# First layer opened by halves with two-bank maxima, and a first head's maxima taken from differences of scores

**Profile.** The page is one execution under the profiler, slowest core; times in us unless marked ns, Lnnn a source line. Parts: engine busy times, 40 slices in busy tenths (PEclk is TensorE's granted clock), DMA queues, the critical chain, the costliest instruction groups (busy, mean ns, idle before and its releaser), DMA issues.

```text
span 1397.5 us, 19682 instructions
## 1 busy us (share of the span) xinstructions
PE 1348.3 (96%) x6195; PEld 773.9 (55%) x6195; DVE 1013.2 (73%) x1422; ACT 808.5 (58%) x1614; POOL 965.3 (69%) x561
## 2 busy tenths in 40 slices
PE   5989999877999999999999999999999999999998
PEld 3877776523455455545554555554555555555864
DVE  8986665698887677767776776686867666676765
ACT  3458887422566666556655655565666555555731
POOL 5001112342889999999999999999999999998210
PEclk8999999975999999999999999999999999999999
DMA  6640000220000200020020010002001100000200
GB/s 164 203 149 18 17 18 11 51 46 2 1 1 1 51 9 0 19 42 1 1 52 9 1 38 22 1 0 52 8 1 32 24 1 0 9 1 24 87 1 15
DMA packets 77882, 41.38 MB, mean 30 GB/s; under 512 B 63821, under 2 KB 69598, under 8 KB 77510
## 3 DMA queue, kind: packets, MB, share of 16 engines
q1 hardware_dynamic: 77798, 40.28, 11.3%
HBM read 26.53 MB, written 13.74 MB: 29 GB/s over the span
## 4 chain that ended last, share of the span: by engine, by line
PE 88%; DVE 10%; issue 1%; ACT 1%; ACTq 0%; DVEq 0%
PE ps L1540 26%; PE ps L1527 15%; PE ps L1528 14%; PE ps L1487 9%; DVE chunk_max L915 4%; DVE chunk_max L1045 3%; PE ps L1474 3%; PE ps L1732 2%; PE ps L1347 2%; PE ps L1348 2%; PE ps L1349 2%; PE ps L1336 2%; PE ps L1338 2%; PE ps L1337 2%; PE ps L1713 1%; PE ps L1714 1%
## 5 line engine op out<-in xcount | busy, mean ns | idle before, releaser
L607 POOL TENSOR_TENSOR psums<-psums,probs 126x1024 f32<-126x1024 f32 (+1 forms) x392 | 821.0, 2094 | 66.4 <-ACT probs L806 11.6
L1045 DVE TENSOR_REDUCE chunk_max<-ps 128x2 f32<-128x1008 f32 (+1 forms) x416 | 473.2, 1183 | 157.2 <-PE ps L1487 156.8
L806 ACT ACTIVATE probs<-ps 126x512 f32<-126x512 f32 (+1 forms) x816 | 413.2, 623 | 268.3 <-PE ps L1528 257.0
L1540 PE MATMUL ps<-probs,v_mem 126*64 126x512 f32 (+1 forms) x1632 | 389.8, 598 | 0.0
L1527 PE MATMUL ps<-q_heads,ring 128*126 128x512 f32 (+1 forms) x816 | 335.4, 411 | 0.5
L1528 PE MATMUL ps<-q_low,ring 128*126 128x512 f32 (+1 forms) x816 | 322.3, 395 | 0.0
L1540 PEld LDWEIGHTS ps<-probs,v_mem 126*64 126x64 f32 (+1 forms) x1632 | 111.6, 136 | 173.4 <-issue 123.0
L1527 PEld LDWEIGHTS ps<-q_heads,ring 128*126 128x126 f32 (+1 forms) x816 | 152.0, 186 | 81.2 <-issue 44.3
L750 ACT CAST ring<-ps 64x252 fp32r<-64x252 f32 (+1 forms) x356 | 128.3, 360 | 117.3 <-PE ps L1474 114.2
L1108 DVE TENSOR_TENSOR xn<-xn,probs 126x512 f32<-126x512 f32 x126 | 178.8, 1419 | 21.9 <-ACT probs L806 16.4
L1487 PE MATMUL ps<-ring,q_heads 64*128 64x504 f32 (+1 forms) x416 | 164.2, 470 | 13.5 <-DVE chunk_max L1045 10.7
(11 more groups left out here) (230 smaller groups left out, 1364.7 us busy)
## 6 DMA issues: line engine op xcount, KB each, us to landing
v_scratch<-v_stage SPq DMA_DIRECT2D x51, 252.0 KB
v_mem<-v_scratch SPq DMA_DIRECT2D x8, 1606.5 KB
ctx_mem<-in_ctx_t SPq DMA_DIRECT2D x3, 803.2 KB, 9.0
vslot<-in_ctx_rows SPq DMA_DIRECT2D x51, 47.2 KB
xn<-rden_scratch SPq DMA_DIRECT2D x14, 128.0 KB
pair_w<-in_f_pairs SPq DMA_DIRECT2D x1, 1351.0 KB, 10.8
pair_w<-in_f_pairs SPq DMA_DIRECT2D x1, 965.0 KB, 7.7
pair_w<-in_f_pairs SPq DMA_DIRECT2D x1, 579.0 KB, 4.4
```

What stands on the lines that cost most here:

```text
L607: pool.tensor_tensor(sums[0:r, 0:width], sums[0:r, 0:width], probs[0:r, n % PROBS, 0:width], ALU.add).then_inc(c_sum, 1)
L806: act.activation(probs[0:r, n % PROBS, cols(half)], ps[0:r, score_bank(t, half), :], ACT.Exp, scale=float(HD) ** -0.5).then_inc(c_exped, 1)
L1045: dve.tensor_reduce(chunk_max[:, h % 2, i:i + 2, c], ps[:, banks[0]:banks[1] + 1, 0:group_tiles(c) * KT], AX, ALU.max).then_inc(c_reduced, 1)
L1540: ins = pe.matmul(ps[half * HD:(half + 1) * HD, B_ACC, :], v_tiles[0:r, h % 2, t, :], probs[0:r, n % PROBS, cols(half)], start=(t == 0), s ...
```

**Timings so far.**

| what | number |
|---|---|
| time, median of 3 runs | 1399.79 us (1399.04 to 1400.19) |
| the profiled execution: time, span | 1399.33 us, 1397.5 us |
| PE busy | 1348.3 us (96%) |
| DVE busy | 1013.2 us (73%) |
| ACT busy | 808.5 us (58%) |
| POOL busy | 965.3 us (69%) |
| chain that ended last | PE 88%, DVE 10% |
| of it, DVE maxima of the first layer (L915) | 4% |
| of it, DVE maxima of the second layer (L1045) | 3% |

**Reference program.**

```python
x = x + _L0_xattn_ref(_layernorm(x), ctx_768, Wq, bq, Wk, bk, Wv, bv)       # one head of width 128
x = x + _L0_ffn_ref(_layernorm(x), ...)                                     # 8 experts, the top one
x = x + _L1_xattn_ref(_layernorm(x), ctx_768, Wq, Wk, Wv, Wo, bo)           # 8 heads of width 64
x = x + _L1_ffn_ref(_layernorm(x), ...)                                     # 32 experts, top 4, and a shared one
# attention: softmax(q k^T * scale, axis=-1) v
```

**Change tried.** First layer: the row of ones is written by VectorE and GpSimd, half each; TensorE runs 30 products on ones ahead and small ones between the transposes; queries are projected, evicted and scored by halves; the negated identity is made during the layer norm; the low parts of the context and of the value weights move from VectorE to GpSimd, and the raw queries are kept in SBUF for GpSimd. A maximum reads two banks. The values' products begin one chunk later, the last three stand behind the maxima, and the accumulators' clearing behind the shift.

Second layer, first head: for two groups a and b of scores, TensorE makes a - b (with negated queries, accumulated in a bank), ScalarE takes relu(a - b) to SBUF, TensorE makes b, and VectorE adds the two and takes the maximum in one operation. 24 such steps cover 12 groups; the 13th goes as before in 4 steps. Keys are projected after the steps in `KEYS_AT`.

```diff
+KEYS_AT = (3, 6, 8, 10, 13, 15, 18, 20, 22, 24)
+QUERIES_FIRST = (16, 21)
...
 # VectorE, first layer
-            dve.memset(f32(keys_hl[CD:CD + 1, :, 0, :]), 1.0).then_inc(a_ones, 1)
+            dve.memset(f32(keys_hl[CD:CD + 1, 0:ONES_AT, 0, :]), 1.0).then_inc(a_ones, 1)
...
             for g in range(CHUNKS):
-                for i in range(TT):
-                    dve.wait_ge(max_scored, TT * g + i + 1)
-                    dve.tensor_reduce(chunk_max0[:, i, g:g + 1], ps[:, i % 4, 0:CK], AX,
+                for i in range(0, TT, 2):
+                    dve.wait_ge(max_scored, TT * g + i + 2)
+                    dve.tensor_reduce(chunk_max0[:, i:i + 2, g], ps[:, i % 4:i % 4 + 2, 0:CK], AX,
                                       ALU.max).then_inc(max_reduced, 1)
...
 # TensorE, first layer
+            pe.wait_ge(consts, 1)
+            for _ in range(30):
+                pe.matmul(ps[:, 5, 0:P], ones[:, :], ones[:, :], start=True, stop=True)
             pe.wait_ge(in_id, 16)
-            turn(0, xn, 0)
-            turned(0)
+            turn_idling(0, xn, 0, 5)
...
             for half in range(2):
+                pe.wait_ge(a_qsb, half + 1)
                 pe.matmul(ps[0:CD + 1, 6 + half, :], wkt0[:, :], q0_t[:, cols(half)], start=True, stop=True).then_inc(a_q, 1)
...
+                    pair = (TT * g + i) // 2
+                    if i % 2 == 0 and pair >= 2:
+                        pe.wait_ge(max_reduced, pair - 1)
                     pe.matmul(ps[:, i % 4, 0:CK], q_max[0:CD + 1, tile_cols(i)],
                               keys_hl[0:CD + 1, g * CH:g * CH + CH, 0, :], start=True, stop=True).then_inc(max_scored, 1)
...
+                    if g and i in (1, 3, 5):
+                        values0((g - 1) * CH + i // 2)
+            for n in (TILES - 3, TILES - 2):
+                values0(n)
...
 # ScalarE, second layer
+            for n in range(FIRST_STEPS):
+                if n < TWO_STEPS:
+                    first = FIRST_PAIRS[2 * n % 3][0]
+                    act.wait_ge(c_max, 4 * n + 2)
+                    if n >= 2:
+                        act.wait_ge(c_reduced, 2 * n - 2)
+                    act.activation(beyond[:, n % 2], ps[:, first:first + 2, 0:GT * KT], ACT.Relu).then_inc(c_over, 1)
+                if n in KEYS_AT:
+                    k_first(EARLY[2] + KEYS_AT.index(n))
...
 # VectorE, second layer
+                    dve.wait_ge(c_over, n + 1)
+                    for half in range(2):
+                        extra = beyond[:, n % 2, half, :]
+                        dve.tensor_tensor_reduce(out=extra, in0=ps[:, FIRST_PAIRS[(2 * n + 1) % 3][half], 0:GT * KT], in1=extra,
+                                                 scale=1.0, scalar=LOWEST, op0=ALU.add, op1=ALU.max,
+                                                 accum_out=chunk_max[:, 0, i + half, c:c + 1]).then_inc(c_reduced, 1)
+
+            for half in range(2):
+                dve.wait_ge(c_qhi, half + 1)
+                dve.tensor_scalar(q_neg[:, cols(half)], ps[:, FIRST_PAIRS[2][half], :], -1.0, None, ALU.mult).then_inc(c_neg, 1)
             for half in range(2):
                 q_lo(0, half, FIRST_PAIRS[2][half])
...
 # TensorE, second layer
+            def first_products(c, i, banks, q_rows, start, stop):
+                pe.wait_ge(c_khi, c + 1)
+                for half, q in enumerate(q_rows):
+                    rows = slice(half * HD, (half + 1) * HD)
+                    ins = pe.matmul(ps[:, banks[half], 0:group_tiles(c) * KT], q[rows, tile_cols(i + half)],
+                                    ring[rows, c % RING, 0:group_tiles(c), 0, :], start=start, stop=stop)
...
+                    if n >= 2:
+                        pe.wait_ge(c_reduced, 2 * n - 2)
+                    first_products(c, i, banks, first_q, True, False)
+                    if n < 2 * STEPS:
+                        pe.wait_ge(c_neg, 1 + i // STEPS)
+                    first_products(c + 1, i, banks, (q_neg, q_neg), False, True)
+                    if n:
+                        pe.wait_ge(c_over, n)
+                    first_products(c + 1, i, FIRST_PAIRS[(2 * n + 1) % 3], first_q, True, True)
```

More of the change, by code:

```diff
@@ L24 @@
 CHUNKS = TILES // CH
+ONES_AT, CLO_FIRST = TILES // 2, 2 * CH
 CK = CH * KT
@@ L59 @@
 FIRST_PAIRS, FIRST_KP = ((0, 1), (2, 3), (6, 7)), 4
+GT = 4
+GROUPS_H = -(-TILES // GT)
+STEPS = TT // 2
+TWO_STEPS = GROUPS_H // 2 * STEPS
+FIRST_STEPS = TWO_STEPS + STEPS
+KEYS_AT = (3, 6, 8, 10, 13, 15, 18, 20, 22, 24)
+QUERIES_FIRST = (16, 21)
+LOWEST = -3.0e38
 EARLY = (3, 3, 5)
@@ L240, in build_program @@
         scored, exped = sems("scored", 2 * CH), sems("exped", 2 * CH)
[L242 removed]
+        shifted = sem("shifted")
         a_q, a_qsb, a_qhi, a_qlo, a_rows, a_chi, a_clo, a_wvs, a_qcopy, a_acczero, a_o, a_out, a_rsum, a_x = (
@@ L260, in build_program @@
             sem(f"c_{n}") for n in ("qproj", "qhi", "qlo", "qlow", "kp", "khi", "kfull"))
-        a_ones, a_clo_late = sem("a_ones"), sem("a_clo_late")
+        a_ones = sem("a_ones")
         c_klo_first, c_klo = sem("c_klo_first"), sem("c_klo")
@@ L270, in build_program @@
         c_kept, c_turn = sem("c_kept"), sem("c_turn")
+        c_neg, c_over = sem("c_neg"), sem("c_over")
         a_lo, a_padd = sems("a_lo", CH), sems("a_padd", CH)
@@ L345, in build_program @@
         q_all, q_shift = q_all2[:, 0, :], q_shift2[:, 0, :]
+        q_raw = probs0[0:CD, 0, :]
         p_hi, p_lo = q_all2[0:KT, 1, :], q_shift2[0:KT, 1, :]
@@ L361, in build_program @@
         psums_v = spread_sums[0:KT]
+        beyond = probs[:, 2:6, 0:GT * KT].rearrange("p (s b) k -> p s b k", s=2)
+        q_neg = q_heads[:, 2, :]
         k_full = probs[HD:P, 0:2, 0:GT * KT].rearrange("p b (n k) -> p b n k", k=KT)
@@ L394, in cols, with context_lo @@
             return slice(half * HALF, (half + 1) * HALF)
-        def context_lo(eng, q, done):
-            part = slice(q * CHUNKS, (q + 1) * CHUNKS)
-            eng.wait_ge(a_chi, q + 1)
+        def context_lo(eng, first, end, done):
+            part = slice(first, end)
+            eng.wait_ge(a_chi, (end - 1) // CHUNKS + 1)
             eng.tensor_tensor(keys_hl[0:CD, part, 1, :], ctx_f.rearrange("p (n k) -> p n k", k=KT)[:, part, :],
@@ L419, in _ @@
                 sp.dma_start(ctx_f[:, part], ctx_t[:, part]).then_inc(in_ctx[q], 16)
-            sp.dma_start(wv1_f, c_wv_in).then_inc(in_wv, 16)
+                if q == 0:
+                    sp.dma_start(wv1_f, c_wv_in).then_inc(in_wv, 16)
             for dst, src in ((w1_in, f0_w1), (sc0, f0_scale), (bi0, f0_bias), (wgt, f0_wgt), (b1_0, f0_b1),
@@ L506, in _ @@
             pool.memset(eps2_col[:, :], EPS * EPS).then_inc(consts, 1)
+            pool.wait_ge(consts, 4)
+            pool.memset(f32(keys_hl[CD:CD + 1, ONES_AT:TILES, 0, :]), 1.0).then_inc(a_rows, 1)
+            pool.wait_ge(a_rows, 1)
             pool.memset(vslot[:, :, CD:CD + 1], 1.0).then_inc(a_rows, 1)
-            pool.wait_ge(a_rows, 1)
+            pool.wait_ge(a_rows, 2)
             pool.memset(f32(q_pad[CD:CD + 1, :]), PAD_SCORE).then_inc(a_rows, 1)
-            pool.wait_ge(a_rows, 2)
+            pool.wait_ge(a_rows, 3)
             pool.memset(wv0[:, D:D + 1], 0.0).then_inc(a_rows, 1)
-            pool.wait_ge(a_rows, 3)
+            pool.wait_ge(a_rows, 4)
             pool.memset(wv0[CD:CD + 1, D:D + 1], 1.0).then_inc(a_rows, 1)
[L514 to L519, removed]
+            pool.wait_ge(ln_out, TT)
+            context_lo(pool, 0, CLO_FIRST, a_clo)
+            pool.wait_ge(a_wvs, 1)
+            pool.wait_ge(a_clo, 1)
+            pool.tensor_tensor(wv1_lo[0:CD, :], wv1_f, f32(wv1_hi[0:CD, :]), ALU.subtract).then_inc(a_wvs, 1)
+            pool.wait_ge(a_wvs, 2)
+            context_lo(pool, CLO_FIRST, CHUNKS, a_clo)
+            for q in range(1, CH):
+                pool.wait_ge(a_clo, q + 1)
+                context_lo(pool, q * CHUNKS, (q + 1) * CHUNKS, a_clo)
+            pool.wait_ge(a_clo, CH + 1)
+            pool.wait_ge(a_qhi, 2)
             pool.tensor_copy(q_shift[0:CD, :], f32(q_max[0:CD, :])).then_inc(a_qcopy, 1)
@@ L522, in _ @@
             pool.tensor_copy(q_pad[0:CD, :], f32(q_max[0:CD, :])).then_inc(a_qcopy, 1)
+            pool.wait_ge(a_qcopy, 2)
+            pool.wait_ge(a_qlo, 1)
+            pool.tensor_tensor(q_all[0:CD, :], q_raw, f32(q_max[0:CD, :]), ALU.subtract).then_inc(a_qlo, 1)
             pool.memset(f32(keys_hl[CD:P, :, 1, :]), 0.0).then_inc(a_rows, 1)
-            pool.wait_ge(a_rows, 5)
+            pool.wait_ge(a_rows, 6)
             pool.memset(f32(keys_hl[CD:CD + 1, TILES - 1, 1, PAD_AT:KT]), 1.0).then_inc(a_rows, 1)
-            pool.wait_ge(a_qcopy, 2)
+            pool.wait_ge(a_qlo, 2)
             with pool.Fori(0, CHUNKS) as g:
@@ L645, in _, with context_hi @@
             std_of(0)
-            for q in range(CH):
+            turned(0, xn_t)
+            def context_hi(q):
                 part = slice(q * CHUNKS, (q + 1) * CHUNKS)
@@ L650, in _ @@
```

(142 more changed lines are left out.)

8 lines of the change are left out of this document (2 added, 6 removed).

**After the run.** Change in run time: -1.0%.

The changed kernel takes 1386.09 us, median of 4 runs (1385.04 to 1386.59), against 1399.99 us before (1399.04 to 1402.61, 4 runs): a ratio of 0.9897, 95% interval 0.988 to 0.9914. That is 13.9 us saved; 21 were forecast, with a range of 1371 to 1389. The profiled execution took 1386.59 us with a span of 1384.8 us.

The account below looks back on a forecast made before the run. VectorE's maxima were taken to set the time in both changed stages. From 1399.8 us, 15 saved in the first layer's opening and 6 in the second layer's first head gave 1379 us, range 1371 to 1389.

Parts of the forecast that it names:

- the opening: First layer: splitting the row, negating early, queries by halves and later values' products save about 15 us, maxima ending near 76 for 91.4.
- the head: Second layer's first head: the 58 us of maxima become about 52, 6 us saved.
- The start: First layer: with the opening's edits the maxima should start near 15 us.
- 136 maxima at about 440 ns each: First layer: after a start near 15 us, 136 maxima at about 440 ns end near 76 us instead of 91.4.
- The mechanism: First head: a bank pair cycles through difference, ScalarE pass, second product and VectorE in turn, 1.6 to 1.9 us per step.
- The mis-sized term: First head before the change: its maxima were put at 58 us, to become about 52.
- The way to a loss: Clock stays low, 24 steps take 2.8 us each, keys 1.5 more, opening gives nothing: about 1410 us; slower had chance 0.04.
- 0.74 from plain subtractions: First head: each new step needs two 512-wide VectorE operations, put at 1.48 us for two like them.

**Why the prediction was right in its total and wrong in its parts.**

- **The measured outcome.** The kernel went from 1399.99 to 1386.09 us, 13.9 us faster, for two reasons of about one size. The first layer's maxima start 8.3 us earlier (16.90 us for 25.19), of which 6.8 us reach the first exponential (97.3 to 90.5). The first head of the second layer takes 52.9 us, from the copy of its query rows to its row maximum, where it took 62.2, since VectorE passes over half as many scores for 24 of its steps. With the first layer's part alone the kernel took 1392.26 us and that head took 62.2 us again.
- **The total and luck.** Of the 21 us forecast, the opening fell 8.2 short, the head gave 3.3 more, and 3.4 went again further on, which leaves 12.7 us between the two profiled executions. That two misses went opposite ways is luck; it brought the total nearer to the forecast than its parts were.
- **The opening: 15 us forecast, 6.8 came.** The start was nearly right (about 15 us forecast, 16.90 measured). The step that failed was that 136 maxima at about 440 ns each would then end near 76 us: they ended at 84.7. A chunk (three tiles of context, eight maxima of one bank or four of two) took 3.83 us, which is 957 ns to a maximum of two banks and 479 to a bank, slower than the 459 of one bank before. From a start at 16.90 us the forecast pace would have ended at 76.7, so the end came 8 us late: by these figures some 5 us from the pace, and some 3 from the second chunk, which took 6.59 us at half of TensorE's clock.
- **What still holds the start.** Which of the opening's edits gave how much of the 8.3 us, no run splits. The added products on ones are now in the chain themselves: they run to 10.39 us, and the first transpose starts at 10.23, though the first tile of the layer norm was there at 8.2.
- **Why the pass was slower: two limits, one behind the other.** The first is TensorE's order. Each chunk puts three products of a value behind each of three pairs of scores and none behind the fourth. The maxima start 1.06, 1.05, 0.86 and 0.86 us apart in turn: 1.05 is TensorE's time for a pair and three products, 0.86 is VectorE's own pace for scores that are ready. With only two buffers of two banks TensorE can't use the light slot to get ahead, and a chunk takes 3.83 us for about 3.56 us of its work. The second limit is the way of the values to memory. An evicted tile of 252 KB is in its write for some 2.9 us, and one of three buffers comes round in 3.74 us. With the products spread evenly alone the kernel took 1384.18 us, with six buffers alone 1384.78, and with both 1379.75; the first exponential came at 89.4, 90.0 and 82.7 us, against 90.5. Either cure alone uncovers the other limit; both together bring the first exponential 14.6 us ahead of the kernel before, about the 15 forecast, though some 3 us of that, by the second chunk's loss in the changed kernel, come from a start at the full clock. The forecast had looked at TensorE and VectorE and had left out the third stage, ScalarE and its writes, which before the change already waited for a transfer at 28 of its 51 evictions, hidden behind maxima of the same pace.
- **The clock at the start.** In the changed kernel TensorE was granted half its clock (1.2 GHz) from 20 to 26 us, after being busy 1.23 of 2 us from 16 to 18 and 1.49 of 2 from 18 to 20. The kernel before had such a stretch too, granted 0.50 from 26 to 34 us, and its first two chunks took 5.42 and 5.66 us for 3.67 later; its maxima reached their pace at 35.80 us, just after the clock was back. Products of 512 columns stood 0.43 us apart in the changed kernel's stretch and 0.23 to 0.24 after it. The Trainium skill, "TensorE: Matmul & The Clock Gate", section "Wait — 56ns, not 53.3ns?", gives 426.7 and 215.7 ns for such products back to back at the two levels; the trace agrees at the low one and stands some 0.02 us above it at the high one. The kernels with the first layer's part alone and with six buffers alone had the fall too (granted 0.86 and 0.73 from 16.2 to 28.7 us for 0.73 here); those with spread products, one-bank maxima or one product per value had 1.00. That need not come from their edits. Over the products on ones, where the code is the same in all of them, the spacing fell from 0.21 to 0.11 us at 5.7, 6.1 and 7.0 us in the three with the fall and at 3.9 to 5.0 in the four without it. What decides it stays open: the kernel with spread products was busy for 1.05 and 1.66 us in the same two stretches.
- **The first head: 6 us forecast, 9.3 came.** The mechanism was right: a difference, ScalarE's pass, a second product and VectorE in turn bound the step, and VectorE waits 14.0 us for ScalarE. The 24 steps took 48.2 us (275.5 to 323.7), 2.0 us each with the ten key projections in them; 1.6 to 1.9 us and 0.7 more per projection, 45 to 53 us in all, were forecast. The mis-sized term was the pass before, put at 58 us of maxima alone: from its first scores to the row maximum it took 61.1 us, with two corrections of the next head's queries of 0.69 us each and waits for TensorE's late products at half clock in it. The new pass took 51.6, about the 52 forecast.
- **The way to a loss.** The forecast feared that a low clock would make the added products dear. The head ran at a granted clock of 0.55 up to 282 us, at 0.98 from there and at 1.00 from 300 us. That did not make the gain: with the old maxima at a clock of 0.50 and 0.73 VectorE was idle for only 2.25 of 54 us.
- **What went again.** In the profiled execution the first mixture's output products took 5.41 us for 3.78, at a granted clock of 0.81 from 255 to 264 us, and the last layer 1.8 us more than before. Neither came with the change in every kernel: with the first layer's part alone, one-bank maxima, spread products alone or six buffers alone the 3.78 us stood, and of the seven other kernels only the one with six buffers and the old order had the longer last layer.

**What to carry to other kernels.**

A pass that streams through three engines has a pace for each, and where two of them are close before a change, a gain on one is worth little until the other is moved too: read what the evicting engine waits for before you speed up the reader. Where banks are taken in pairs, halve the count of buffers in your mind as well, and spread the other work evenly over the slots. Look at the spacing of single instructions and not only at its mean: 0.957 us here was 1.05 and 0.86 in turn, and a mean of 3.68 us a chunk was 3.43 at the full clock and about 4.2 at half of it. An operation of VectorE on scores can be halved by letting ScalarE, where it is idle, take relu(a - b), but the step is then a chain of four turns on three engines, not the sum of the busiest.

**What the runs showed of the hardware that was not expected.**

- The combined add and maximum of 504 columns from a bank and from SBUF took 680 ns in the groups, but its instances stand 0.60 us apart (299.93, 300.53 and 301.13 us), where the forecast had taken 0.74 from plain subtractions of 512 columns.
- Two-bank maxima of 756 columns that find their scores ready start 0.86 us apart (12 in 10.37 us in the kernel with one product per value, at the full clock), where two of one bank take 0.92. In the changed kernel half of the maxima start 0.86 us apart too; the others wait for TensorE and start 1.05 us apart.
- With three buffers 202 GB/s of values were written, with six buffers and the old order of products also 202, and with six buffers and spread products 220. Single writes of 252 KB took some 2.9 us, and now and then more: 4.55 us in the kernel with one-bank maxima. The Trainium skill, "DMA: Bandwidth & Descriptors", section "Anatomy of one DMA — SWDGE (gpsimd) path", puts most of a transfer's fixed cost of about 2 us in the memory's receipt, for another path of issue than the one used here. No run here splits the 2.9 us of a write, but six buffers taking every wait away agrees with a cost that overlaps.
